# First expert product with the expert matrix as the stationary operand

**Profile.** One profiled execution on the slowest core, in us unless ns is written; L12 is line 12 of the kernel. 1 busy time (PEld: TensorE's weight loads), 2 busy tenths in 40 slices (PEclk: granted clock), 3 DMA queues, 4 the chain that ended last, 5 costly groups with the idle time before them and its releaser, 6 DMA issues.

```text
span 53.2 us, 1112 instructions; the slowest of 8 cores (52.1 to 53.2 us)
## 1 busy us (share of the span) xinstructions
PE 44.7 (84%) x386; PEld 33.8 (64%) x388; DVE 34.9 (66%) x110; ACT 32.6 (61%) x111; POOL 11.3 (21%) x40
## 2 busy tenths in 40 slices
PE   0004699999999999989994999999999999999920
PEld 0002587725987695789923999785326489989910
DVE  0016868543899999998989999669775207340630
ACT  4500529756997999896999385997255760460200
POOL 4604878878874000000000000000000000000000
PEclk9999999999999999999999999999999999999999
DMA  0567999900001799999899999950000000000011
GB/s 0 126 91 200 320 271 274 373 31 0 0 6 49 145 139 188 403 320 305 259 348 265 302 320 366 360 206 3 0 0 0 0 0 0 12 0 0 0 44 55
DMA packets 3189, 7.69 MB, mean 145 GB/s; under 512 B 360, under 2 KB 1008, under 8 KB 3184
## 3 DMA queue, kind: packets, MB, share of 16 engines
q1 hardware_dynamic: 3184, 7.62, 48.5%
HBM read 7.48 MB, written 0.14 MB: 143 GB/s over the span
## 4 chain that ended last, share of the span: by engine, by line
PE 77%; ACT 8%; DMA 6%; DVE 2%; issue 2%
PE bank L398 11%; PE bank L429 7%; PE bank L441 7%; PE bank L342 7%; DMA xs_in<-xs 6%; PE bank L347 5%; PE bank L358 5%; PE bank L338 5%; PE bank L372 4%; PE bank L435 4%; ACT ex L620 4%; PE bank L363 4%; PE bank L352 3%; PE bank L381 2%; PE bank L392 2%; ACT kT L599 2%
## 5 line engine op out<-in xcount | busy, mean ns | idle before, releaser
L769 DVE SCALAR_TENSOR_TENSOR ahead<-probs_row,probs,tie 128x256 bf16<-128x256 f32 x16 | 6.7, 478 | 0.0
L398 PE MATMUL bank<-vS,AT 128*128 128x128 f32 x48 | 6.2, 279 | 0.0
L398 PEld LDWEIGHTS bank<-vS,AT 128*128 128x128 f32 x48 | 5.7, 192 | 0.1
L748 DVE TENSOR_TENSOR qk<-bank,rn 128x512 f32<-128x512 f32 x8 | 5.0, 682 | 0.0
L744 DVE TENSOR_REDUCE ssq<-sq 128x4 f32<-128x512 f32 x5 | 3.3, 682 | 2.3 <-ACT sq L589 2.3
L620 ACT ACTIVATE ex<-bank,neg_max 128x64 f32<-128x64 f32 x16 | 4.3, 369 | 0.4 <-DVE neg_max L774 0.4
L454 PE MATMUL bank<-ident,xc 128*128 128x128 f32 x1 | 0.5, 472 | 4.7 <-DVE xc L809 4.7
L358 PE MATMUL bank<-ident,qk 128*128 128x128 f32 x32 | 4.4, 274 | 0.0
L358 PEld LDWEIGHTS bank<-ident,qk 128*128 128x128 f32 x32 | 3.7, 141 | 0.8 <-DVE qk L748 0.5
L429 PE MATMUL bank<-w_in,picked 128*64 128x512 f32 x16 | 4.1, 611 | 0.0
L363 PE MATMUL bank<-wvo,xT 128*128 128x512 f32 x8 | 4.0, 606 | 0.0
(11 more groups left out here) (173 smaller groups left out, 98.3 us busy)
## 6 DMA issues: line engine op xcount, KB each, us to landing
w_in<-w SPq DMA_DIRECT2D x8, 512.0 KB, 12.3
probs_row<-probs_dram SPq DMA_DIRECT2D x2, 512.0 KB, 6.8
wqk_in<-wk_T SPq DMA_DIRECT2D x2, 256.0 KB, 4.9
wv_in<-wv SPq DMA_DIRECT2D x2, 256.0 KB, 6.6
wo_in<-wo_T SPq DMA_DIRECT2D x2, 256.0 KB, 6.6
wqk_in<-wq_T SPq DMA_DIRECT2D x2, 128.0 KB, 3.6
wqk_in<-wq_T SPq DMA_DIRECT2D x1, 256.0 KB, 5.0
xs_in<-xs SPq DMA_DIRECT2D x1, 140.5 KB, 3.0
```

Of the source, the lines that this page charges most:

```text
L398: mm = pe.matmul(OB[dst], AT[:, g, h, blk, :], vS[:, src, g * G + h, :], start=(first and h == 0), stop=(last and h == G - 1))
L748: return dve.tensor_tensor(qk[:, g, t, w, :].rearrange("p (h d) -> p h d", h=G), PJ[g][t][name][:, :].rearrange("p (h d) -> p h d", h=G), ...
L769: return dve.scalar_tensor_tensor(out=ahead[:, t, e, :], in0=probs_row[:, e, :], scalar=probs[:, t, e:e + 1], in1=tie[:, t, :], op0=ALU.su ...
```

**Old kernel.**

| | us |
|---|---|
| time, median of 3 runs | 55.95 (55.37 to 56.12) |
| profiled execution: span of its slowest core (its own time is not recorded apart from the span) | 53.2 |
| spans of the 8 cores | 52.1 to 53.2 |
| TensorE (PE) busy | 44.7 (84%) |
| TensorE weight loads (PEld) | 33.8 (64%) |
| VectorE (DVE) busy | 34.9 (66%) |
| ScalarE (ACT) busy | 32.6 (61%) |

**Computes.**

```python
xin = xb[m]                                        # (8, 64, 128), the picked tokens
h = gelu(einsum('nekd,edf->nekf', xin, w1))        # w1: (8, 128, 512)
h = einsum('nekf,efd->nekd', h, w2)                # w2: (8, 512, 128)
out = zeros.at[flat_idx].add(g[..., None] * h)     # gated, added back to the tokens
```

**Change tried.**

`up` takes a 128x128 piece of the expert matrix as the stationary operand and the 64 picked tokens as the moving one, so that the hidden layer comes out turned; the gelu writes it where `down` reads it. `turn_hidden`, its copies and the tile `hid` go. In TensorE's list the four `up` stand together, then `turn1`, then the four `down`; `ends1` moves from behind `cross1` to behind `diag1`. PSUM banks are dealt anew.

```diff
-        WB = [bank[7], bank[4]]
-        UPB = [bank[2], bank[7], bank[0], bank[0]]
-        HB = [bank[7], bank[4], bank[3], bank[3]]
-        YB = [bank[4][:, 0:D], bank[1][:, 0:D], bank[2][:, 0:D], bank[0][:, 0:D]]
+        WB = [bank[3], bank[4]]
+        UPB = [bank[2], bank[7], bank[0], bank[3]]
+        YB = [bank[0][:, 0:D], bank[4][:, 0:D], bank[7][:, 0:D], bank[2][:, 0:D]]
...
             def up(i):
-                for j in range(2):
-                    e = 2 * i + j
-                    mm = pe.matmul(UPB[i][j * K:(j + 1) * K, :], picked[:, e * K:(e + 1) * K], w1_in[:, e, :],
-                                   start=True, stop=True)
-                return mm
-
-            def turn_hidden(i):
                 for f in range(FT):
-                    mm = pe.transpose(HB[i][:, f * P:(f + 1) * P], hid[:, i, f * P:(f + 1) * P], ident[:, :])
+                    for j in range(2):
+                        e = 2 * i + j
+                        mm = pe.matmul(UPB[i][:, f * P + j * K:f * P + (j + 1) * K], w1_in[:, e, f * P:(f + 1) * P],
+                                       picked[:, e * K:(e + 1) * K], start=True, stop=True)
                 return mm
...
             done("diag1", diag(1))
+            done("ends1", ends(1))
             pe.wait_ge(dve_step, dve_at["attn0"])
             done("turn0", turn_attn(0))
             done("cross1", cross(1))
-            done("ends1", ends(1))
             pe.wait_ge(act_step, act_at["AT00"])
             done("O00", values_out(0, 0, 0, 0, first=True, last=False))
...
             done("up2", up(2))
+            pe.wait_ge(dve_step, dve_at["gate0"])
+            pe.wait_ge(load_1[0], 16)
+            done("up0", up(0))
+            pe.wait_ge(dve_step, dve_at["inv1"])
+            pe.wait_ge(load_1[3], 16)
+            done("up3", up(3))
             pe.wait_ge(dve_step, dve_at["attn1"])
             done("turn1", turn_attn(1))
-            pe.wait_ge(load_1[0], 16)
-            done("up0", up(0))
-            pe.wait_ge(act_step, act_at["gelu2"])
-            done("h2", turn_hidden(2))
             pe.wait_ge(act_step, act_at["gelu1"])
             pe.wait_ge(dve_step, dve_at["cW1"])
-            done("h1", turn_hidden(1))
-            pe.wait_ge(load_1[3], 16)
-            done("up3", up(3))
-            pe.wait_ge(act_step, act_at["gelu0"])
-            done("h0", turn_hidden(0))
-            pe.wait_ge(dve_step, dve_at["ch1"])
             pe.wait_ge(load_2[1], 16)
             done("dn1", down(1))
-            pe.wait_ge(act_step, act_at["gelu3"])
-            done("h3", turn_hidden(3))
+            pe.wait_ge(act_step, act_at["gelu2"])
             pe.wait_ge(load_2[2], 16)
             done("dn2", down(2))
...
             done("W0", turn_onehots(0))
+            pe.wait_ge(dve_step, dve_at["AT11"])
             done("O10", values_out(1, 0, 0, 0, first=False, last=True))
...
+            def gelu(i):
+                return act.activation(hid_T[:, i, :, :].rearrange("p f s -> p (f s)"), UPB[i][:, :], ACT.Gelu_apprx_tanh)
```

More of the change, by code:

```diff
@@ L178, in norm_attention_and_expert_choice_ffn_kernel @@
         picked = sb("picked", [P, E * K])
-        hid = sq[:, 0:1, :, :, :].rearrange("p g t (i j) d -> p (g t i) (j d)", i=2)
         hid_T = sq[:, 1:2, :, :, :].rearrange("p g t (i j) d -> p (g t i) j d", i=2)
@@ L547, in _ @@
             done("up2", up(2))
+            pe.wait_ge(dve_step, dve_at["gate0"])
[4 more added lines that the diff above has]
+            done("up3", up(3))
             pe.wait_ge(dve_step, dve_at["attn1"])
             done("turn1", turn_attn(1))
-            pe.wait_ge(load_1[0], 16)
-            done("up0", up(0))
-            pe.wait_ge(act_step, act_at["gelu2"])
-            done("h2", turn_hidden(2))
             pe.wait_ge(act_step, act_at["gelu1"])
             pe.wait_ge(dve_step, dve_at["cW1"])
-            done("h1", turn_hidden(1))
-            pe.wait_ge(load_1[3], 16)
-            done("up3", up(3))
-            pe.wait_ge(act_step, act_at["gelu0"])
-            done("h0", turn_hidden(0))
-            pe.wait_ge(dve_step, dve_at["ch1"])
             pe.wait_ge(load_2[1], 16)
             done("dn1", down(1))
-            pe.wait_ge(act_step, act_at["gelu3"])
-            done("h3", turn_hidden(3))
+            pe.wait_ge(act_step, act_at["gelu2"])
             pe.wait_ge(load_2[2], 16)
             done("dn2", down(2))
-            pe.wait_ge(act_step, act_at["ch0"])
+            pe.wait_ge(act_step, act_at["gelu0"])
             pe.wait_ge(load_2[0], 16)
             done("dn0", down(0))
-            pe.wait_ge(dve_step, dve_at["ch3"])
+            pe.wait_ge(act_step, act_at["gelu3"])
             pe.wait_ge(load_2[3], 16)
@@ L714, in _ @@
             act.preload_act_table_set("gelu_apprx_tanh_and_others")
+            act.wait_ge(pe_step, pe_at["up1"])
+            done("gelu1", gelu(1))
             act.wait_ge(pe_step, pe_at["up2"])
[L716 to L720, removed]
+            done("gelu2", gelu(2))
+            act.wait_ge(pe_step, pe_at["up0"])
+            done("gelu0", gelu(0))
             act.wait_ge(pe_step, pe_at["up3"])
-            done("gelu3", act.activation(hid[:, 3, :], UPB[3][:, :], ACT.Gelu_apprx_tanh))
-            act.wait_ge(pe_step, pe_at["h0"])
-            done("ch0", act.activation(hid_T[:, 0, :, :].rearrange("p f s -> p (f s)"), HB[0][:, :], ACT.Copy))
+            done("gelu3", gelu(3))
             act.wait_ge(pe_step, pe_at["dn1"])
@@ L962, in _ @@
             done("AT11", attn_T(1, 1))
-            dve.wait_ge(pe_step, pe_at["h1"])
-            done("ch1", dve.tensor_copy(hid_T[:, 1, :, :].rearrange("p f s -> p (f s)"), HB[1][:, :]))
             dve.wait_ge(act_step, act_at["yh1"])
@@ L967, in _ @@
                                                  in1=y_hl[:, 1, 0, :].bitcast(fp32r), op0=ALU.mult, op1=ALU.subtract))
-            dve.wait_ge(pe_step, pe_at["h3"])
-            done("ch3", dve.tensor_copy(hid_T[:, 3, :, :].rearrange("p f s -> p (f s)"), HB[3][:, :]))
             dve.wait_ge(act_step, act_at["yh2"])
```

**Predicted.** TensorE's own time was taken to bound the kernel from the gather to the scatter. The terms 3.1 - 2.1 + 0.3 - 0.2 gave 1.1 us more, taken as 0.9, for 56.8 us, range 54.6 to 57.8.

**Outcome.**

| | before | after |
|---|---|---|
| time, median of 4 runs each, us | 55.75 (55.37 to 56.12) | 56.8 (56.06 to 57.84) |
| ratio, 95% interval | | 1.02 (1.0131 to 1.027) |
| profiled execution: time, span of its slowest core, us | span 53.2 | 56.67, span 54.7 |
| TensorE (PE) busy, us | 44.7 | 45.5 |
| weight loads (PEld) busy, us | 33.8 | 37.7 |

By the interval the kernel became 1.3% to 2.7% slower. Two of its four runs (56.94 and 57.84 us) count as slow; the other two, 56.06 and 56.67 us, lie 1.1% above the median before, so the size of the loss is less sure than the interval says. VectorE and ScalarE lost 1.2 and 1.1 us of work, the copies of the turned hidden layer, and the end gained nothing by it. Weight loads grew by 3.9 us.

A forecast was written before the change was run, and what follows sets the result against it.

The forecast's parts named there:

- TensorE is the limit from the gather to the scatter: From gather to scatter TensorE never rests, so its own time counts; gelu, copies and result adds hide behind it.
- The sixteen turns removed: Turns of the hidden layer on TensorE go, saving about 2.1 us; their hidden copies on ScalarE and VectorE give nothing.
- The first product, 3.1 us more: First product: 64 records, each paced by a full 128x128 fp32 load at 0.107 us, take 6.9 us against about 3.8.
- The wait ahead of values_out: Half-array ends move ahead of turn0; attention copies of 1.21 us hide only behind cross1, 0.9 us, opening about 0.3 us.
- Grouping: Second products placed together save about 0.2 us of refills, an estimate from 48 records in 2.77 us.
- The sum of 1.1 us: Whole kernel: 3.1 - 2.1 + 0.3 - 0.2 = 1.1 us more, taken as 0.9 since part of the wait may close.
- 0.18 faster: First product: a warm full load costs at most about 0.065 us, block 4.2 us, kernel about 54.2; chance 0.18.
- 0.37 slower: First product: the 64-column stream does not hide behind the next load, adding 3.5 us, about 60.3 us; chance 0.37.

**Why the prediction was right.**

Predicted were 56.8 us, in 54.6 to 57.8; measured were 56.8. The main cause of the loss: each of the 64 records of the new first product loads a full 128x128 fp32 matrix, and they go at the pace of these loads, 0.1125 us each. The block takes 7.20 us where the three old blocks took 3.89 in the chain (1.87 + 1.01 + 1.01), 3.31 us more; the turns it makes needless took 2.20.

That the two times agree to the tenth is partly luck. The forecast stood on a median before of 55.95 us and 0.9 more; with a fourth run the median before is 55.75, and 1.05 more was measured. The terms were off by +0.21, -0.10, +0.03 and -0.10 us, which nearly cancel.

- **TensorE is the limit from the gather to the scatter.** This held. With the old first product (tokens stationary, 512 columns moving) put into the new order and the turns left out, the block shrank by 3.62 us to 3.58, and the kernel, at 52.98 us, was 3.5 below one with the block at 7.25. The copies taken from VectorE and ScalarE gave nothing.
- **The sixteen turns removed, about 2.1 us.** The chain of before has them at 1.02 + 0.59 + 0.59 = 2.20 us.
- **The first product, 3.1 us more, because the load and not the stream sets the pace.** This was the heart of it, and was argued from four records with only 16 moving columns in a slow early stretch, scaled to the later speed: 0.105 to 0.125 us a record. That loads slow down there in the same proportion as streams was assumed; the granted clock is 1.0 in that stretch, so it does not show why it is slow. Measured were 0.1125, so 3.31 us more. Doubling the moving columns to 128 left the block at 7.25 us. Cutting the weights into two halves of the array, with the same multiplications, brought it to 3.88 us and the kernel to 54.66 us, 1.4% below the kernel before (ratio 0.986, 0.977 to 0.995), though in each execution one or two cores ended late, so that only 1.8 of about 3.2 us reached the time. A fixed cost that only fp32 records on the full array have would look the same in these runs. The Trainium skill, page "TensorE: Matmul & The Clock Gate", section "LDWEIGHTS (loading the stationary operand)", gives a load as its columns divided by 1.2 in ns; for 128 columns that is an estimate of 107 ns. The pace of 112.5 ns a record agrees within 5%; one load's own record lasts 192 ns in the trace, as the loads overlap.
- **The wait ahead of values_out, 0.3 us.** With the half-array ends moved ahead, the stretch from the diagonal products to the first product grew by 0.33 us, net of 0.15 us that the ends saved by standing behind other half-array work; TensorE stood idle for 0.41 us until ScalarE had copied the attention. Putting the ends back alone brought all 0.33 us back in the trace, and the kernel to 55.92 us.
- **Grouping, 0.2 us saved.** It was 0.30: the second products, now in one block, went from 3.79 to 3.64 us, 0.15 where 0.2 was estimated, and the turn of the attention, now behind full-array work, from 0.59 to 0.44, which was not counted. The Trainium skill, page "TensorEngine Tiling (Array Packing)", section "Key Properties", says that changing the tiling mode drains the engine; the 0.15 us of each such block agree.
- **The sum of 1.1 us was cut to 0.9 "since part of the wait may close".** This step missed: no part of the wait closed. By the chain the terms are 3.31 - 2.20 + 0.33 - 0.30 = 1.14 us, and the three stretches of the traces differ by 1.12. The uncut sum was the better one.

The chances were spread widely (0.18 faster, 0.37 slower by over 2%); behind the early stretch the trace of before has no record with a full fp32 load and a stream under 128 columns. There was a closer row than the one used: the attention's last products, 128 moving columns at 0.1125 us a record (16 in 1.80), are an upper bound for 64 columns with the same load. It does not tell whether load or stream sets that pace; only together with the 16-column records does it.

**What to carry to other kernels.**

Choosing which operand stands still is choosing how many columns are loaded. Here the swap cut no stream time worth having (with the weights cut into halves, 128 records of 64 columns take 3.88 us; the old 16 records of 512 took 3.58 in the same order), but it loaded 64 matrices of 128 columns in place of 16 of 64. Before swapping, price each fp32 record at the larger of its load and its stream (on the full array here 0.1125 us with 64 or 128 moving columns, 0.43 with 512); with a short moving operand and full width the load wins, and two halves of the array with loads of their own can take that back. And when a block is moved for its own sake, look at what it was covering: the ends covered a ScalarE copy, and moving them saved 0.15 us and opened 0.41.

**What the runs showed of the hardware that was not expected.**

- With its weights cut into two halves of the array, the first product's 128 records of 64 columns load and stream in 3.88 us, 0.030 us each, although one such load lasts 138 ns in the trace and a full one 192. The Trainium skill, page "TensorEngine Tiling (Array Packing)", section "Key Properties", says that different tiles can load weights and multiply in parallel; this run agrees, as half of the pace of a full load (0.1125 us) would be 0.056.
- A block of four transposes takes 0.44 us behind full-array work and 0.58 to 0.59 behind half-array work, and the ends 0.47 us behind half-array and 0.62 behind full-array work: 0.15 us for a change of form, in either direction.
